# Edge records that carry integer indices, and GpSimd transfers that take their offsets from them

### What does this kernel compute?

```python
edge_index = jnp.stack([src, dst])
h = jnp.maximum(_layernorm(x, axis=-1), 0.0)
x = x + _L0_gnn_ref(h, edge_index, ...)                  # attention over the edges into dst, softmax per dst
h = jnp.maximum(_layernorm(x, axis=-1), 0.0)
x = x + _L1_gnn_ref(h, edge_attr_128, ..., src, dst)      # mish(h[src] + edges @ W_e), summed per dst, then an MLP
h = jnp.maximum(_layernorm(x, axis=-1), 0.0)
x = x + _L2_gnn_ref(h, L2_gnn_factors, src, dst, ...)     # relu([h[src], factors[dst]] @ Wm), summed per src
h = jnp.maximum(_layernorm(x, axis=-1), 0.0)
x = x + _L3_gnn_ref(h, edge_index, edge_weight, ...)      # weight * (h @ W)[dst], summed per src, elu, layernorm
```

### What does the change do?

The sorted records now have two layouts. By dst: the key dst as float, then src and dst as integer bits. By src: the key src as float, src and the pointer to a summed row as integer bits, and the weight. The pointer table is written as int32. GpSimd's gathers read their offsets straight from the loaded record, so the cast, its tile and its semaphore are gone; GpSimd waits for the load itself, and SyncE's load of a record buffer waits until the gathers that read the buffer before have landed.

```diff
@@ tables
-        "factors": dram("t_factors", EPAD, D), "ptr": dram("t_ptr", 2 * P * LO, 1), ...
+        "factors": dram("t_factors", EPAD, D), "ptr": dram("t_ptr", 2 * P * LO, 1, I32), ...
@@ count_keys
             for k in range(2):
-                nc.vector.tensor_copy(s["rec"][:, :, k], ints[:, k, :])
+                nc.vector.tensor_copy(s["rec"][:, k, :, 0], ints[:, k, :])
+                nc.vector.tensor_copy(s["rec"][:, k, :, 1].bitcast(I32), ints[:, 0, :])
...
+            nc.vector.tensor_copy(s["rec"][:, 1, :, 2].bitcast(I32), ints[:, 1, :])
+            nc.vector.memset(s["rec"][:, 1, :, 3], 0.0)
...
-            nc.vector.tensor_tensor(jump[:, :, :], jump[:, :, :], node[:, :, :], ALU.add).then_inc(pointed, 2)
+            nc.vector.tensor_tensor(whole[:, :, :], jump[:, :, :], node[:, :, :], ALU.add).then_inc(pointed, 2)
@@ Spread: placed, listed, point
-            self.nc.vector.tensor_copy(self.rec[:, m, :, 0:REC], self.s["rec"][:, bass.ds(g * PAIR, PAIR), :]).then_inc(self.s_rec, 1)
+            self.nc.vector.tensor_copy(self.rec[:, m, :, 0:REC], self.s["rec"][:, self.k, bass.ds(g * PAIR, PAIR), :]).then_inc(self.s_rec, 1)
...
-                self.nc.gpsimd.indirect_dma_start(self.rec[:, m, j, 2:3], None, self.pointers,
+                self.nc.gpsimd.indirect_dma_start(self.rec[:, m, j, 2:3].bitcast(I32), None, self.pointers,
@@ Edges
     def load(self, sp, users):
         def stage(g, q, m):
+            reused(sp, self.gathered[m], q * 16 * SLOTS * sum(f is not None for f in self.fields))
+            self.apart(sp)
             for s in users:
                 done(sp, s, g, 4)
...
-    def indices(self, dve):
-
-        def stage(g, q, m):
-            dve.wait_ge(self.loaded[m], q * 32 + 32)
-            reused(dve, self.gathered[m], q * 16 * SLOTS * sum(f is not None for f in self.fields))
-            for k, field in enumerate(self.fields):
-                if field is not None:
-                    last = self.nc.vector.tensor_copy(self.index[:, m, k], self.rec[:, m, :, field])
-            last.then_inc(self.s_idx, 1)
-        return stage
...
@@ goals has loaded as a wait of its own, as has aims
+            dve.wait_ge(self.loaded[m], q * 32 + 32)
@@ run_pool; fetch likewise
         def gather(g, q, m):
-            done(pool, self.s_idx, g)
+            pool.wait_ge(self.loaded[m], q * 32 + 32)
...
-                                                 bass.IndirectOffsetOnAxis(ap=self.index[:, m, k, j:j + 1], axis=0),
+                                                 bass.IndirectOffsetOnAxis(ap=self.rec[:, m, j, self.fields[k]:self.fields[k] + 1].bitcast(I32), axis=0),
@@ factor_edges; the other three edge stages likewise
-            pipelined(dve, [(ph.indices(dve), 0), (operand, 2), (scan, 4), ...
+            pipelined(dve, [(operand, 2), (scan, 4), ...
@@ graph_edges, weigh
                 done(dve, s_h, g)
+                dve.wait_ge(ph.loaded[m], q * 32 + 32)
```

More of the change, by code:

```diff
@@ L56, in tables, with dram @@
 def tables(nc):
-    def dram(name, rows, cols):
-        return nc.dram_tensor(name, (rows, cols), F32).ap()
+    def dram(name, rows, cols, dt=F32):
+        return nc.dram_tensor(name, (rows, cols), dt).ap()
     return {
@@ L65, in tables @@
         "by_dst": dram("t_by_dst", SROWS, REC + D), "by_src": dram("t_by_src", SROWS, REC + D),
-        "factors": dram("t_factors", EPAD, D), "ptr": dram("t_ptr", 2 * P * LO, 1), "hi_src": dram("t_hi_src", 1, EPAD), "hi_dst": dram("t_hi_dst", 1, EPAD),
+        "factors": dram("t_factors", EPAD, D), "ptr": dram("t_ptr", 2 * P * LO, 1, I32), "hi_src": dram("t_hi_src", 1, EPAD), "hi_dst": dram("t_hi_dst", 1, EPAD),
     }
@@ L226, in count_keys @@
         node, jump, has, high = (ph.sb(n, shape) for n, shape in (("node", [P, 2, LO]), ("jump", [P, 2, LO]), ("has", [P, 2, LO]), ("high", [P, 2])))
-        pointed = ph.sem("pointed")
+        pointed, whole = ph.sem("pointed"), ph.sb("whole", [P, 2, LO], I32)
         keyed, loaded, folded, wvec, step, below, raised = (ph.sem(n) for n in ("keyed", "loaded", "folded", "wvec", "step", "below", "raised"))
@@ L242, in count_keys @@
         keys = [(s["ints"][:, 0, :], a["src_col"]), (s["ints"][:, 1, :], a["dst_col"]), (s["iota"][:, :], a["iota"]), (w["ident"][:, :], a["ident"]),
-                (s["rec"][:, :, 2:4], a["rec_col"]), (s["iotap"][:, :], a["iotap"]), (s["tri"][:, :, :], a["tri"])]
+                (s["rec"][:, 0, :, 2:4], a["rec_col"]), (s["iotap"][:, :], a["iotap"]), (s["tri"][:, :, :], a["tri"])]
         loads = [(w["hmask"][:, :], a["hmask"]), (w["expand"][:, :], a["expand"]),
@@ L271, in _ @@
             sp.wait_ge(pointed, 6)
-            sp.dma_start(t["ptr"].rearrange("(h p l) o -> p h (l o)", h=2, p=P), jump[:, :, :]).then_inc(cleared, 16)
+            sp.dma_start(t["ptr"].rearrange("(h p l) o -> p h (l o)", h=2, p=P), whole[:, :, :]).then_inc(cleared, 16)
             sp.wait_ge(cleared, 2 * 16 * 2 + 16)
@@ L628, with __init__ @@
 class Spread:
-    def __init__(self, ph, w, s, table, rows, pointers=None, places=None, ranks=None):
+    def __init__(self, ph, w, s, k, table, rows, pointers=None, places=None, ranks=None):
         self.ph, self.nc, self.s, self.table, self.rows, self.pointers, self.places, self.ranks = ph, ph.nc, s, table, rows, pointers, places, ranks
+        self.k = k
         self.rec, self.place = ph.sb("prec", [P, 4, PAIR, REC + D]), ph.sb("place", [P, 4, PAIR], I32)
@@ L740, in attention_inputs @@
         pl, rk = Places(ph, w, a, t, s, 1, PAIR), Ranks(ph, a, s, 1, PAIR)
-        sc = Spread(ph, w, s, t["by_dst"], a["edge_attr"], places=pl, ranks=rk)
+        sc = Spread(ph, w, s, 1, t["by_dst"], a["edge_attr"], places=pl, ranks=rk)
         block = new_block(nc, c, ph.all)
@@ L1004, in mlp @@
         up2 = ph.sem("up2")
-        sc = Spread(ph, w, s, t["by_src"], t["factors"], pointers=t["ptr"])
+        sc = Spread(ph, w, s, 0, t["by_src"], t["factors"], pointers=t["ptr"])
         block = new_block(nc, c, ph.all)
@@ L1237, in __init__ @@
         self.rec, self.nxt = self.sb("rec", [P, 4, SLOTS, 4]), self.sb("nxt", [P, 4, SLOTS])
-        self.index, self.goal = self.sb("index", [P, 4, 2, SLOTS], I32), self.sb("goal", [P, 4, SLOTS], I32)
+        self.goal = self.sb("goal", [P, 4, SLOTS], I32)
         self.same, self.aim, self.held = self.sb("same", [P, 4, SLOTS]), self.sb("aim", [P, 4, SLOTS]), self.sb("held", [P, 4, SLOTS])
@@ L1245, in __init__ @@
         self.own, self.init, self.zeroed = self.sem("own"), self.sem("init"), self.sem("zeroed")
-        self.s_idx, self.s_goal, self.s_k, self.s_kr, self.s_flag, self.s_msg, self.s_scan, self.s_back, self.s_rows, self.s_aim, self.s_held = self.step(
-            "idx", "goal", "k", "kr", "flag", "msg", "scan", "back", "rows", "aim", "held")
+        self.s_goal, self.s_k, self.s_kr, self.s_flag, self.s_msg, self.s_scan, self.s_back, self.s_rows, self.s_aim, self.s_held = self.step(
+            "goal", "k", "kr", "flag", "msg", "scan", "back", "rows", "aim", "held")
     def load(self, sp, users):
         def stage(g, q, m):
+            reused(sp, self.gathered[m], q * 16 * SLOTS * sum(f is not None for f in self.fields))
+            self.apart(sp)
             for s in users:
@@ L1392, in gather @@
                 self.nc.gpsimd.indirect_dma_start(self.got[0][:, m, j, :], None, x,
-                                                  bass.IndirectOffsetOnAxis(ap=self.index[:, m, 0, j:j + 1], axis=0),
+                                                  bass.IndirectOffsetOnAxis(ap=self.rec[:, m, j, self.fields[0]:self.fields[0] + 1].bitcast(I32), axis=0),
                                                   bounds_check=limit, oob_is_err=True).then_inc(self.gathered[m], 16)
@@ L1440, in message_edges @@
     with ExitStack() as c:
-        ph = Edges(nc, c, w, "F1", t["by_dst"], 1, 0, None, [XW, D])
+        ph = Edges(nc, c, w, "F1", t["by_dst"], 0, 1, None, [XW, D])
         ph.ident = w["ident"]
@@ L1461, in second @@
                 sp.dma_start(ph.got[1][:, m], t["by_dst"][bass.ds(g * BLK, BLK), REC:].rearrange("(j p) d -> p j d", p=P)).then_inc(fetched[m], 16)
-            pipelined(sp, [(ph.load(sp, [ph.s_idx, ph.s_goal, ph.s_k]), 0), (second, 0), (pl.load(sp), 0)], GROUPS, 4)
+            pipelined(sp, [(ph.load(sp, [ph.s_goal, ph.s_k]), 0), (second, 0), (pl.load(sp), 0)], GROUPS, 4)
         @block.gpsimd
@@ L1503, in scan @@
                                              ph.sums[:, 1 - b, BLK - 1:BLK], ALU.mult, ALU.add).then_inc(ph.s_scan, 1)
-            pipelined(dve, [(ph.indices(dve), 0), (pl.picks(dve, (0, 1)), 3), (mish, 5), (scan, 5), (numerator, 4), (weigh_argument, 4), (clip, 3), (ph.flags(dve, ph.s_scan), 3), (pl.picks(dve, (2, 3)), 3), (ph.goals(dve), 3), (pl.keep(dve), 3), (pl.hots(dve), 1)], GROUPS, 4)
```

(19 more changed lines are left out.)

### What did one profiled run look like?

The page is one execution under the profiler, slowest core; times in us unless marked ns, Lnnn a source line. Parts: engine busy times, 40 slices in busy tenths (PEclk is TensorE's granted clock), DMA queues, the critical chain, the costliest instruction groups (busy, mean ns, idle before and its releaser), DMA issues. The chain is left out here.

```text
span 4405.8 us, 84033 instructions
## 1 busy us (share of the span) xinstructions
PE 2997.1 (68%) x17474; PEld 2329.5 (53%) x17474; DVE 3214.4 (73%) x12307; ACT 2240.0 (51%) x5694; POOL 2943.8 (67%) x2650
## 2 busy tenths in 40 slices
PE   5318886455454559977777769999999677553432
PEld 4217775222222237756555558888888455332321
DVE  7619996777777748876777758888887699765554
ACT  7417775111111116658777746666666444354443
POOL 0354444777777757756777767777777566477777
PEclk9759998555555559989999989999999899855555
DMA  3149998333333328873333234444443799732221
GB/s 29 52 121 312 308 307 252 90 86 93 89 97 91 98 77 283 282 227 75 85 90 91 70 119 154 152 153 153 152 154 130 210 282 288 195 70 67 67 65 57
DMA packets 780735, 635.93 MB, mean 144 GB/s; under 512 B 309152, under 2 KB 589983, under 8 KB 780628
## 3 DMA queue, kind: packets, MB, share of 16 engines
q1 hardware_dynamic: 705364, 499.14, 39.0%
q0 software_dynamic: 75264, 135.68, 11.1%
HBM read 356.51 MB, written 288.47 MB: 146 GB/s over the span
## 5 line engine op out<-in xcount | busy, mean ns | idle before, releaser
L1365 POOL DMA_INDIRECT F_got<-t_att,F_index x392 | 457.3, 1167 | 141.7 <-issue 118.3
L686 POOL DMA_INDIRECT t_by_dst<-A_prec,A_place x196 | 198.2, 1011 | 254.4 <-DVE A_prec L655 222.4
L1209 PE MATMUL C_psO<-k_w,C_r 128*128 128x128 f32 x3136 | 366.2, 275 | 0.0
L1209 PEld LDWEIGHTS C_psO<-k_w,C_r 128*128 128x128 f32 x3136 | 358.1, 192 | 0.0
L1392 POOL DMA_INDIRECT G_got<-t_x,G_index x196 | 239.8, 1224 | 133.8 <-DVE G_index L1275 86.7
L1365 POOL DMA_INDIRECT J_got<-t_x,J_index x196 | 221.7, 1131 | 105.8 <-issue 56.7
L673 POOL DMA_INDIRECT C_prec<-t_ptr,C_pindex x196 | 230.1, 1174 | 81.5 <-issue 53.5
L1374 POOL DMA_INDIRECT t_sum_dst<-F_rows,F_goal x196 | 226.7, 1157 | 66.2 <-issue 57.1
L1365 POOL DMA_INDIRECT F_got<-t_x,F_index x196 | 206.8, 1055 | 92.7 <-issue 49.4
L1408 PE MATMUL J_psK<-k_ident,J_rec 128*128 128x128 f32 x196 | 51.7, 417 | 296.2 <-ACT J_kr L1431 278.5
L2037 PE MATMUL F_psV<-k_ident,F_v 128*8 128x128 f32 x196 | 49.6, 407 | 293.9 <-DVE F_m L1959 254.2
(11 more groups left out here) (330 smaller groups left out, 10914.6 us busy)
## 6 DMA issues: line engine op xcount, KB each, us to landing
t_att<-A_o SPq DMA_DIRECT2D x98, 288.0 KB
t_x<-B_xo SPq DMA_DIRECT2D x98, 260.0 KB, 3.2
C_x<-t_x SPq DMA_DIRECT2D x98, 260.0 KB, 2.6
t_x<-C_xo SPq DMA_DIRECT2D x98, 260.0 KB
t_x<-C_xp SPq DMA_DIRECT2D x98, 260.0 KB, 2.1
G_xd<-t_x SPq DMA_DIRECT2D x98, 260.0 KB, 4.7
A_x<-in_x SPq DMA_DIRECT2D x98, 256.0 KB
t_gat<-A_o SPq DMA_DIRECT2D x98, 256.0 KB
```

Of the source, the lines that this page charges most:

```text
L686: self.nc.gpsimd.indirect_dma_start(self.table, bass.IndirectOffsetOnAxis(ap=self.place[:, m, j:j + 1], axis=0), self.rec[:, m, j, :], Non ...
L1209: last = nc.tensor.matmul(psO[:, j * P:(j + 1) * P], r[:, b, k, j * P:(j + 1) * P], w["w2"][:, k, :], start=(k == 0), stop=(k == 3))
L1365: nc.gpsimd.indirect_dma_start(self.got[k][:, m, j, :], None, x, bass.IndirectOffsetOnAxis(ap=self.index[:, m, k, j:j + 1], axis=0), bound ...
```

### How fast was the old version?

| | |
|---|---|
| time, median of 3 runs | 4424.22 us (4423.14 to 4429.6) |
| profiled execution, its own time | 4407.59 us |
| its span | 4405.8 us |
| VectorE (DVE) busy | 3214.4 us, 73% |
| TensorE (PE) busy | 2997.1 us, 68% |
| GpSimd (POOL) busy | 2943.8 us, 67% |
| ScalarE (ACT) busy | 2240.0 us, 51% |

### Did it help?

The kernel now needs 0.52% less time.

The kernel takes 4404.99 us (median of 5, 4404.06 to 4407.12) against 4424.22 us (4423.14 to 4431.54) for the kernel before on the same chip: ratio 0.9948, 95% interval 0.9937 to 0.9959, 19.2 us less. Medians differ from chip to chip: the kernel before took 4424.22, 4411.53 and 4424.55 us on the three occasions when it was timed repeatedly. So medians are compared only where both kernels were timed together on one chip, and stage lengths come from traces.

A forecast was written before the change was run, and what follows sets the result against it. GpSimd was taken to bound the three stages with eight or twelve transfers per group, VectorE to be next limit in the factor stage. -13 - 5 + 1 = -17 us gave 4407 us, range 4382 to 4426.

The forecast's parts named there:

- 5 us for three stages: Three stages with eight or twelve indirect transfers per group, GpSimd the limit: 5 us saved together, from few small mid-stage waits.
- 13 us for the factor stage: Factor stage: 19 us is the most it can give; 13 us counted, as SyncE gets one more wait per load.
- VectorE is thus the next limit: Factor stage: without cast and wait VectorE's step takes 6.87 us, against 7.26 us per group before.
- The waits for the copied index: Last stage: 48.5 us of gather waits are almost wholly one 41.42 us wait at its start, not for the cast.
- GpSimd's 86.7 us: Factor stage: GpSimd's index wait in 45 of 49 groups, forecast as not gained because GpSimd is ahead of need.
- The term of about 1 us: Start of the kernel: the extra conversions and the fill cost about 1 us.
- The rival case: Factor stage: SyncE is the real limit, its added wait costs 15 us, giving 4439 us; slower by over 0.2%: 0.10.
- SyncE was taken to issue nearly without pause: Factor stage: SyncE issues nearly without pause and gets one more wait and increment per load, so 13 us are counted.

### Why the prediction met the time and missed the place

The forecast was 4407 us and the time is 4404.99 us. The sum behind it was wrong in both large terms: 5 us for three stages, where one of them alone gave 15, and 13 us for the factor stage, where the runs show at most 6 us on one chip and 9 to 11 us, from a single trace, on another. The errors cancelled, so that the time was met is luck.

**The main cause of the 19 us is message_edges, which became 15 us shorter because GpSimd's transfers there are held up less by VectorE.** The stage takes 589.5 to 590.3 us in every trace with the index copied by VectorE, and 572.4 to 575.0 us in every trace with direct offsets and otherwise unchanged instructions. With direct offsets in this stage alone the kernel was 16.8 us faster than before on the same chip, of 23.1 us for the whole change there.

**Step that failed: "I give the three stages 5 us together, for the few small waits in mid-stage."** The three edge stages limited by GpSimd were taken to be fixed, since no transfer is removed and GpSimd hardly waits in them. The limit was named rightly, but a transfer's duration was treated as a constant. The page before already showed that it is not: the scatters of message_edges have a longer mean than those of attention_edges.

```profile
L1374 POOL DMA_INDIRECT t_sum_dst<-F_rows,F_goal x196 | 226.7, 1157 | 66.2 <-issue 57.1
...
L1374 POOL DMA_INDIRECT t_gat<-F_rows,F_goal x196 | 198.5, 1013 | 72.7 <-issue 58.5
```

After the change the scatters of message_edges took 1039 ns in the mean. A scatter that began 0.12 to 0.57 us into VectorE's scan, which reads two operands from SBUF, ended 0.80 us after the scan and took 1.73 us in the mean instead of 0.98. With the scan replaced by instructions of the same total length and one SBUF operand (the stage's sums left out), transfers that began as early in them took 0.99 us, and the stage with the copy fell from 589.5 to 577.0 us. And in the last stage of the kernel before, whose scan takes one operand from PSUM, 12 transfers that began 0.1 to 0.7 us into it took 0.97 to 1.07 us. The Trainium skill (GPSIMD Engine Reference, 8. Key points) says that GpSimd shares its SBUF interfaces with VectorE and names contention "with DVE instructions in a 2-port perf mode or with two SBUF inputs". The traces agree for two SBUF inputs, with the numbers above.

**What moved the scan.** Before, VectorE stood at the head of its turn until the record load had landed, although nothing in that turn but the copy needed it. After, it has one long wait per turn instead of two, for the landing of an earlier scatter. These are its longest waits in message_edges, before and then after (engine, line, waited for: us in total, times, longest):

```profile
DVE F_index L1275 <- DMA F_nxt<-t_by_dst: 71.0, 49, 4.6
DVE F_same L1286 <- DMA t_sum_dst<-F_rows,F_goal: 67.6, 42, 3.5
```

```profile
DVE F_same L1282 <- DMA t_sum_dst<-F_rows,F_goal: 110.2, 41, 3.5
```

That moved the scan against GpSimd's eight transfers: in 430 us, 33 scatters began 0.12 to 0.57 us into a scan before and 9 after, while 5 and 30 began in its last 0.15 us and were not held up. With only the wait for the load put back, and the offsets still direct, the stage took 584.2 us instead of 574.6: the wait is 9.6 of the 15 us. How much of the remainder is the copy itself, how much its semaphore to GpSimd and how much the earlier release of the record buffer was not tried.

**Step that failed: "VectorE is thus the next limit" in the factor stage, and the 13 us.** The expected saving was VectorE's wait of 31.6 us for the record load and the copy. The wait did vanish from VectorE, but VectorE did not then run without pause: other waits took its place. These are its waits in the stage, in the same form, before and then after:

```profile
DVE G_index L1275 <- DMA G_nxt<-t_by_src: 31.6, 31, 5.0
...
DVE G_flag L1329 <- ACT G_kr L1431: 7.1, 4, 2.7
```

```profile
DVE G_flag L1326 <- ACT G_kr L1428: 35.8, 26, 3.1
DVE G_xh L1639 <- ACT G_h L205: 10.2, 4, 9.1
```

and GpSimd's, after, where the 86.7 us of waiting for the copied index had stood:

```profile
POOL G_got L1389 <- DMA G_nxt<-t_by_src: 92.1, 36, 19.7
...
POOL G_got L1389 <- DVE G_xh L1639: 14.4, 6, 3.3
```

GpSimd waits as long for the load itself, and VectorE waits for ScalarE in place of the load. The DMA share suggests why no engine's wait is worth much here. The steady part of the stage, before and then after (window, its length, busy us and count of PE, PEld, DVE, ACT, POOL, granted clock, DMA share, GB/s):

```profile
3500.00:3780.00 280.00, 218.70 (x1232) 156.02 (x1230) 257.73 (x711) 137.23 (x338) 185.60 (x150) 0.96 1.05 283
```

```profile
3500.00:3780.00 280.00, 218.08 (x1204) 151.92 (x1203) 248.09 (x656) 131.49 (x328) 168.96 (x146) 0.95 1.08 277
```

The 16 DMA engines are shown as fully occupied in both kernels, at 283 and 277 GB/s, and the change moves no byte less. It is the share and not the rate that is full: in attention_inputs the same engines moved 309 GB/s at a share of 1.00.

```profile
500.00:700.00 200.00, 171.25 (x1100) 148.50 (x1100) 199.30 (x1190) 159.08 (x367) 91.56 (x92) 1.00 1.00 309
```

The window of 300 us in the page before showed 0.83 only because it ran on into the next stage. The record load landed 4.9 us after issue in the median before and 5.8 us after. How much of the 13 us is there depends on the chip. On one, the stage took 397.8 and 397.1 us with the copy and 396.3 and 392.0 us with direct offsets; on another, 407.8 us with the copy, in a single trace, and 396.7 to 398.8 us with direct offsets. There it is 9.0 us less in the full change than with direct offsets in message_edges alone. That full DMA engines are the limit is the reading of these rows; it was not tested by taking traffic away.

**What was right.** The waits for the copied index in the stages limited by GpSimd were the waits at the stages' starts: in the last stage GpSimd's first gather waited 41.42 us before and 40.40 us after, now for the load. GpSimd's 86.7 us in the factor stage were no gain: it waits 92.1 + 14.4 us there after. The row that shows the first:

```profile
3838.79 1.01 POOL L1362 DMA_INDIRECT J_got<-t_x,J_rec  x1 [40.40 <-DMA J_nxt<-t_by_src]
```

The term of about 1 us for the extra conversions at the start measured 0.6 us (303.5 to 304.1), within the 0.8 us by which that stage differs among three traces of the kernel before. The rival case, in which SyncE's added wait costs the factor stage 15 us, did not come: the stage is at most 5.7 us longer with direct offsets, and shorter on the two chips where both forms were traced. SyncE was taken to issue nearly without pause there; its instructions fill 80% of the 280 us above before and 82% after, so it had some room.

**What stays open.** Outside message_edges the change is worth 6.3 to 6.9 us: that is what the kernel gained with the copy kept in that stage (4411.53 to 4404.64 us), and what direct offsets in the other three edge stages added (4407.77 to 4401.49 us). On the second of these two chips the traces put most of it in the factor stage (9.0 us less), with attention_outputs and message_edges each 2.6 us longer against it. In the traces the last stage is shorter by about 3 us (567.9 to 569.6 us with the copy in it; 564.3 to 567.6 us with direct offsets), and attention_outputs, whose code is unchanged, is longer by about 2 us (341.6 to 342.3 against 343.2 to 344.5 us) wherever the stage ahead of it has direct offsets. Why the kernel before takes 4411.5 us on one chip and 4424 us in the two other timings was not found, and no trace of it lies at 4424 us. Its three traces, at spans of 4405.8, 4411.7 and 4415.6 us, have the factor stage at 395.8, 397.8 and 400.8 us, so the direct offsets may be worth more in that stage where the kernel is slower; this is not shown.

### What carries over to other kernels?

Where GpSimd's indirect transfers limit a stage, their duration is not a constant: look at which transfers are long in the timeline and at what VectorE reads at the moment they begin. What it is worth to take a wait off VectorE is then not the wait's length (71.0 us of waiting were worth 9.6 us here), because it shifts every long two-operand instruction against GpSimd's transfers. And before a stage is given a gain for a vanished wait, read the DMA share of a window that lies wholly inside it.

### What did the runs show of the hardware that was not expected?

- A scatter of 128 rows that began 0.12 to 0.57 us into a scan with two SBUF operands (1.28 us) ended 0.80 us after the scan, in all 33 cases of 430 us; the row at 2219.27 is one, with 1.76 us. One that began 0.05 us into a scan kept 0.97 us, and those that began in its last 0.15 us kept 0.97 to 1.02 us, all in this stage. In six bn_stats with one SBUF operand (1.26 us) transfers that began in their first 0.55 us took 0.99 us, and in a scan of the same size with one operand in PSUM 0.97 to 1.07 us.
- A plain multiplication of two SBUF tensors does the same for an indirect transfer: begun 0.27 us into one of 0.68 us, the gather took 1.29 us. The Trainium skill (SBUF — State Buffer, Who interferes with whom) says that `tensor_tensor` with both inputs in SBUF contends with GpSimd's reads, and the traces agree. It also reports a probe in which `tensor_tensor` did not stall DMA; for these indirect transfers the traces show the stall, and the measurement decides.
- The same kernel before took 4411.53 us on one chip and 4424.22 and 4424.55 us in two other timings, a difference of 13 us or 0.3%, two thirds of the effect that was studied. Stage lengths within traces were steadier: message_edges stayed within 0.8 us over its four traces with the copy and the scan, from at least two chips.
